# Mask rows of three stacks copied together, and the row-max work of a causal attention dealt 44, 18, 18, 16

**Profile.** How to read it: one execution, slowest core, us unless ns; L and a number is a source line. 1 busy time by engine, 2 the same in 40 slices (tenths; PEclk the granted TensorE clock), 3 DMA queues, 4 the chain that set the end, 5 groups by cost and what they waited for, 6 DMA issues and landing times.

```text
span 170.3 us, 3550 instructions; the slowest of 8 cores (164.8 to 170.3 us)
## 1 busy us (share of the span) xinstructions
PE 147.1 (86%) x1328; PEld 97.7 (57%) x1328; DVE 110.8 (65%) x295; ACT 79.6 (47%) x152; POOL 45.8 (27%) x110
## 2 busy tenths in 40 slices
PE   0479989999999999895899929999998899998743
PEld 0369768886576775662455515555665675665321
DVE  3797874674969679576879926889982330045351
ACT  3228796741133251216448306475668665483310
POOL 4475909700030302000222301223223530222000
PEclk9999999999999999999789975999999999999985
DMA  6798864659752541542454774000000000000003
GB/s 146 226 308 283 248 178 123 194 119 272 208 149 67 136 78 18 159 119 75 126 61 58 183 220 171 4 2 4 0 4 2 4 2 4 0 4 0 0 0 123
DMA packets 15928, 17.35 MB, mean 102 GB/s; under 512 B 2656, under 2 KB 12384, under 8 KB 15656
## 3 DMA queue, kind: packets, MB, share of 16 engines
q1 hardware_dynamic: 15912, 17.14, 37.7%
HBM read 7.93 MB, written 0.52 MB: 50 GB/s over the span
## 4 chain that ended last, share of the span: by engine, by line
PE 64%; DVE 17%; ACT 9%; DMA 4%; POOL 2%; issue 2%; SPq 0%; DVEq 0%; ACTq 0%; POOLq 0%
PE banks L961 11%; PE banks L1063 10%; PE banks L1016 10%; PE banks L1048 8%; PE banks L1020 8%; DVE junk L755 5%; PE banks L1071 4%; PE banks L1023 3%; DMA qs<-mt 3%; DVE rest L801 2%; DVE mx L758 2%; ACT split L565 2%; PE banks L922 2%; ACT pt L649 2%; DMA ks<-in_x 2%
## 5 line engine op out<-in xcount | busy, mean ns | idle before, releaser
L649 ACT ACTIVATE pt<-banks 128x512 f32<-128x512 f32 (+3 forms) x72 | 41.2, 599 | 29.7 <-PE banks L1048 29.0
L755 DVE CUSTOM_DVE_ANT_0 junk<-banks,strip 128x512 bf16<-128x512 f32 x64 | 42.6, 685 | 5.3 <-PE banks L961 5.1
L961 PE MATMUL banks<-ks,qs 96*128 96x512 bf16 x96 | 37.4, 407 | 3.2 <-DVE mx L755 2.3
L524 POOL TENSOR_SCALAR_AFFINE_SELECT pt<-pt 32x128 f32<-32x128 f32 x64 | 19.6, 309 | 67.7 <-ACT pt L649 67.0
L1048 PE MATMUL banks<-qs,ks 106*128 106x128 bf16 (+7 forms) x288 | 28.7, 226 | 4.4 <-DMA qs<-mt 3.3
L1048 PEld LDWEIGHTS banks<-qs,ks 106*128 106x128 bf16 x288 | 21.5, 101 | 16.1 <-issue 5.4
L758 DVE TENSOR_REDUCE mx<-banks 128x1 f32<-128x512 f32 x32 | 22.0, 687 | 5.9 <-PE banks L961 5.8
L1063 PE MATMUL banks<-pt,vg 128*32 128x128 f32 (+7 forms) x576 | 24.4, 288 | 0.6 <-POOL pt L524 0.6
L961 PEld LDWEIGHTS banks<-ks,qs 96*128 96x128 bf16 x96 | 9.3, 100 | 18.9 <-DVE mx L755 9.2
L495 POOL TENSOR_TENSOR w_lo<-ks,w_hi 128x512 fp32r<-128x512 f32 x8 | 10.3, 1285 | 30.0 <-ACT w_hi L549 30.0
L1063 PEld LDWEIGHTS banks<-pt,vg 128*32 128x32 f32 x576 | 13.3, 112 | 7.6 <-issue 2.6
(11 more groups left out here) (95 smaller groups left out, 186.0 us busy)
## 6 DMA issues: line engine op xcount, KB each, us to landing
ks<-split SPq DMA_DIRECT2D x48, 128.0 KB, 2.4
ks<-in_x SPq DMA_DIRECT2D x8, 256.0 KB, 6.2
qs<-split SPq DMA_DIRECT2D x24, 64.0 KB, 2.0
ks<-in_wk SPq DMA_DIRECT2D x4, 256.0 KB, 6.7
ks<-in_wq SPq DMA_DIRECT2D x4, 256.0 KB, 5.6
ks<-in_wv SPq DMA_DIRECT2D x1, 1024.0 KB, 9.7
wo_sb<-in_wo SPq DMA_DIRECT2D x1, 1024.0 KB, 6.8
ks<-k_rows SPq DMA_DIRECT2D x4, 160.0 KB
```

The costliest lines, as they stand in the source:

```text
L524: pool.affine_select(out=blk, in_=blk, compare_op=ALU.is_ge, fill=0.0, base=0, pattern=[[0, HG], [1, OWN]], channel_multiplier=-1).then_in ...
L649: act.activation(dst, src, ACT.Exp, scale=Q_SCALE).then_inc(s_exp, 1)
L755: dve.tensor_tensor_reduce(junk[:, AT[x] % RING, :], ring_bank(x), strip[:, :], 1.0, LOW, ALU.add, ALU.max, dst).then_inc(s_emptied, 1)
L961: pe.matmul(bank, qs[0:TERMS, t, j, i * P:(i + 1) * P], ks(t)[0:TERMS, j, c * CH:(c + 1) * CH], start=True, stop=True).then_inc(s_filled, 1)
```

**Timings so far.**

| what | value |
|---|---|
| median of the runs | 171.79 us |
| profiled execution, slowest core (7) | 170.3 us span |
| spans of the eight cores | 164.8 to 170.3 us |
| TensorE busy | 147.1 us (86%) |
| VectorE busy | 110.8 us (65%) |
| ScalarE busy | 79.6 us (47%) |
| max unit on VectorE, masked (line 755) | 64, mean 685 ns |
| max unit on VectorE, plain (line 758) | 32, mean 687 ns |
| idle of line 1048 (scores) until DMA qs<-mt | 3.3 us of its 4.4 |
| chain that ended last | TensorE 64%, VectorE 17%, ScalarE 9%, DMA 4% |

**Computes.**

```python
x: (2, 1024, 512); 32 heads of 16; 8 experts of rank 16
n = layernorm(x)
q, k, v = n @ Wq.T + bq, n @ Wk.T + bk, n @ Wv.T + bv          # per head
att = softmax(where(causal, q @ k.T / sqrt(16), -inf)) @ v
x = x + att @ Wo.T + bo
n = layernorm(x)
p = softmax(n @ router_w.T + router_b); w = gates of the top 2, normalised
y = x + ((n @ A_e) * w_e) @ B_e * 8/16, summed over the experts e
```

**Modification.**

- The last two projections change places: K of stack 3, second half, is now before V of the last token tile.
- The number of max units of stacks 1, 2 and 3 that are done before the steps of the round ahead was 16 each and is now 20, 14 and 8. In the projections there are then 44 units (40 before), in round 0 18 (24), in round 1 18 (24), in round 2 16 (8), over its first 11 steps instead of its first 7. The max rows of stack 3 move from step 41 to step 45; round 3 starts with step 48.
- The mask rows of stacks 1, 2 and 3 are copied by one pair of DMAs instead of three.
- The two DMAs of stack 1's max rows are issued right behind them, ahead of the wait for the end of the projections and of the loads of `xq` and `bo`.
- VectorE empties all but the last max unit of a projection before it takes that projection's first remainder (`rest_1`), where it had emptied half between `rest_1` and `part_3`, and the other half behind.

```diff
-        ("k", 3, 0), ("v", 5, 0), ("v", 6, 0), ("q", 3, 0), ("v", 7, 0), ("k", 3, 1)]
+        ("k", 3, 0), ("v", 5, 0), ("v", 6, 0), ("q", 3, 0), ("k", 3, 1), ("v", 7, 0)]
...
-LAST_UNITS = TT - 1
-EARLY = 16
+LAST_UNITS = TT + 3
+
+EARLY = (NU, 20, 14, 8)
...
-ROOMS = {9: 6, 10: 6, 11: 2, 12: 5, 13: 3, 14: 2, 15: 2, 16: 6, 17: 1, 18: 6, 19: 3}
+ROOMS = {9: 6, 10: 6, 11: 2, 12: 5, 13: 3, 14: 2, 15: 3, 16: 6, 17: 1, 18: 4, 19: 7}
...
-            def mask_rows(t):
-                sp.dma_start(ks(t)[MASK_ROW:ROWS], k_rows[:, :].unsqueeze(1).to_broadcast([TT + MROWS, HT, L])).then_inc(s_rows[t], 16)
-                sp.dma_start(qs[MASK_ROW:MAX_ROW, t, :, :],
-                             q_rows[:, :].unsqueeze(1).to_broadcast([TT, HT, NQ])).then_inc(s_rows[t], 16)
+            def mask_rows(t0, t1):
+
+                k_all = stacks[MASK_ROW:ROWS, t0:t1, :, :].rearrange("p t j l -> p (t j) l")
+                q_all = qs[MASK_ROW:MAX_ROW, t0:t1, :, :].rearrange("p t j n -> p (t j) n")
+                sp.dma_start(k_all, k_rows[:, :].unsqueeze(1).to_broadcast([TT + MROWS, (t1 - t0) * HT, L])).then_inc(s_rows[t0], 16)
+                sp.dma_start(q_all, q_rows[:, :].unsqueeze(1).to_broadcast([TT, (t1 - t0) * HT, NQ])).then_inc(s_rows[t0], 16)
...
-            for t in range(1, NT):
-                mask_rows(t)
+            mask_rows(1, NT)
+            load_max_rows(sp, 1)
 
             sp.wait_ge(s_proj, NPROJ)
...
             sp.dma_start(bo_row[:, :], bo.to_broadcast([P, D])).then_inc(s_xq, 16)
-            load_max_rows(sp, 1)
             sp.dma_start(wo_sb[:, :, :], wo).then_inc(s_wo, 16)
...
                 items = AFTER_PROJ[u]
-                half = len(items) // 2
+                ahead = max(0, len(items) - 1)
+                for x in items[:ahead]:
+                    empty(x)
                 if PROJ[u][0] != "v":
                     rest_1(u)
-                for x in items[:half]:
+                for x in items[ahead:]:
                     empty(x)
                 if u == 6:
                     causal_masks()
                 if PROJ[u][0] != "v":
                     part_3(u)
-                for x in items[half:]:
-                    empty(x)
```

More of the change, by code:

```diff
@@ L180, in ring_schedule @@
     items = [("max unit", 0, v) for v in range(NU)] + [("max unit", 1, v) for v in range(4)]
-    items += [("max rows", 0)] + [("max unit", 1, v) for v in range(4, EARLY)]
+    items += [("max rows", 0)] + [("max unit", 1, v) for v in range(4, EARLY[1])]
     for u in ROOMS:
@@ L185, in ring_schedule @@
     for t in range(NT - 1):
-        items = [("max unit", t + 1, v) for v in range(EARLY, NU)]
+        items = [("max unit", t + 1, v) for v in range(EARLY[t + 1], NU)]
         if t + 2 < NT:
@@ L190, in ring_schedule @@
         if t + 2 < NT:
-            items += [("max rows", t + 1)] + [("max unit", t + 2, v) for v in range(2, EARLY)]
+            items += [("max rows", t + 1)] + [("max unit", t + 2, v) for v in range(2, EARLY[t + 2])]
         else:
@@ L272, in block_kernel @@
         qs = sb("qs", [P, NT, HT, NQ], BF16)
-        stacks = [sb(f"ks{t}", [P, HT, L], BF16) for t in range(NT)]
-        x_in = stacks[2][:, :, :].rearrange("p j l -> p (j l)").bitcast(F32).rearrange("p (i d) -> p i d", i=TT)
-        staged = stacks[3][:, :, :].rearrange("p j l -> p (j l)").bitcast(F32).rearrange("p (i d) -> p i d", d=D)
+        stacks = sb("ks", [P, NT, HT, L], BF16)
+        x_in = stacks[:, 2, :, :].rearrange("p j l -> p (j l)").bitcast(F32).rearrange("p (i d) -> p i d", i=TT)
+        staged = stacks[:, 3, :, :].rearrange("p j l -> p (j l)").bitcast(F32).rearrange("p (i d) -> p i d", d=D)
         w_stage, wv_stage = staged[:, 0:STAGE, :], staged[:, STAGE:STAGE + KC, :]
@@ L318, in ks @@
         def ks(t):
-            return stacks[t][:, :, :]
+            return stacks[:, t, :, :]
         banks = ctx.enter_context(nc.psum_tensor("banks", [P, 8, CH], F32))
@@ L330, in block_kernel @@
         s_moved = [sem(f"parts_in_stack{i}") for i in range(SB)]
-        s_rows = [sem(f"mask_rows_copied{t}") for t in range(NT)]
+        s_rows = [sem("mask_rows_of_first_copied"), sem("mask_rows_of_others_copied")]
         s_mrow, s_y = sem("max_rows_loaded"), sem("y_stored")
@@ L441, in _ @@
             sp.wait_ge(s_masks, 2)
-            mask_rows(0)
+            mask_rows(0, 1)
             load_max_rows(sp, 0)
@@ L1037, in scores_T @@
                     pe.wait_ge(s_mrow, 16 * MROWS * (t + 1))
-                    pe.wait_ge(s_rows[t], 16 * 2)
+                    pe.wait_ge(s_rows[min(t, 1)], 16 * 2)
                 if p >= 2:
```

**Effect.** New time over old: 0.9541, so faster.

| | before | changed |
|---|---|---|
| median | 171.39 us (170.42 to 172.0, 4 runs) | 163.58 us (163.25 to 163.79, 4 runs) |
| ratio, 95% interval | | 0.9541 [0.9502, 0.9579] |
| spans of the eight cores | 164.8 to 170.3 us | 160.1 to 161.2 us |
| TensorE / VectorE busy, core 7 | 147.1 / 110.8 us | 143.5 / 111.0 us |
| round 0 starts, core 7 | 77.46 us | 78.16 us |

The starts are those of the first score matmuls of steps 0, 16, 32 and 48 in TensorE's timeline. Round 0 gives 9.4 us and round 1 3.8 us; round 2 takes 2.2 us back, the part behind it 1.2 us and the projections 0.7 us.

A forecast was written before the change was run, and what follows sets the result against it. TensorE was taken to bound the projections; TensorE, VectorE's max-unit reductions and one plain wait the rounds. Terms -3.3 - 1.4 - 1.5 + 0.8 + 1.0 = -4.4 gave about 167.2 us; stated 167.0 us, range 163.5 to 170.0.

The forecast's parts named there:

- The max rows are issued ahead of the late loads: minus 3.3 us, and 1.4 us of clock.: Start of round 1: TensorE's 3.33 us stall for stack 1's max rows goes, and half the 2.7 us clock loss behind it.
- The half that I counted of the low clock behind the wait: Behind the stall ahead of round 1: clock 0.79 over 13 us costs 2.7 us, of which 1.4 us was expected back.
- V as the last projection needs no cut; of the idle time I take 1.5 us.: First 12.5 us of round 0: no last cut and six fewer units recover 1.5 of 2.35 us TensorE idle time.
- my terms for it (3.3 and 1.5 us): Round 0 and the wait at its end: 3.3 us from earlier max rows, 1.5 us from TensorE idle time.
- TensorE's unit work only moves: 0.8 us among the projections, the rest even, and about 1 us of new wait ahead of round 3.: Dealing of max units: four more in projections cost 0.8 us, rounds balance, stack 3's later max rows add about 1 us.
- the 3.5 us that I took from the transpose of the max rows to their landing: Ahead of round 3: stack 3's max rows need some 3.5 us to land, giving a new wait of about 1 us.
- The fear of the other side: Projections and round 3: banks held up, TensorE stopped over 3 us, low clock, 174 us; slower by over 1%: 0.07.
- the round 0 term: Start of round 0: 1.5 us of the 2.35 us of TensorE idle time expected back.

**Why the time fell, and where the prediction missed.**

**Main cause.** The kernel before lost its time at two places where TensorE stood still and then ran at the low clock: at the start of round 0, around the cut of the last K projection, and at the start of round 1, where it waited for the max rows of stack 1. Two parts of the change clear both: the projection order (K ahead of V at the end) and the place of the two DMAs that carry the max rows.

| what was changed | time, us | ratio to the kernel before |
|---|---|---|
| only the projection order (two runs; two more took 169.1 and 169.3 us) | 164.8 | 0.9648 [0.9534, 0.9762] |
| only the place of the max-row DMAs | 166.6 | 0.9835 [0.9735, 0.9936] |
| these two together | 164.43 | 0.9627 [0.9544, 0.9710] |
| all of the change | 163.58 | 0.9541 [0.9502, 0.9579] |
| all but the projection order | 169.3 | 0.9994 [0.9902, 1.0086] |
| all but the queue (three pairs of copies, max rows behind the loads of `xq` and `bo`) | 167.5 | 0.9882 [0.9731, 1.0032] |

By these numbers the order is the larger part, on two runs only. The gains do not add up, as both parts let the max rows land earlier. In the changed kernel neither can be missed: with either put back, all eight cores waited for the max rows again, up to 3.7 us. The time is that of the slowest core, and in the trace before the three cores that waited longest (3.3 to 4.5 us, the others 0.7 to 1.8 us) are the three slowest.

**"The max rows are issued ahead of the late loads: minus 3.3 us, and 1.4 us of clock."** Right in kind and about right in size. Moved alone, the two DMAs gave 166.6 us: 2.7 us below the kernel before of the same session, 4.8 us below its median in the first. The half that I counted of the low clock behind the wait was too little: the granted clock from 101 to 114 us went from 0.79 to 1.00, by the same estimate all of the 2.7 us. The step was also incomplete: I had the place on the queue decide when they land. In the changed kernel with the order put back they were issued at 84.4 us and landed near 96, behind the mask rows, whose start at 82.3 us hangs on the last K projection. With the rest of the change in place, the order was needed for the wait to go.

**"V as the last projection needs no cut; of the idle time I take 1.5 us."** This is the term that was mis-sized. I left out the clock of that stretch, though its row said 0.86: 1.8 us of 12.5 by the same estimate that I used behind the wait. It also had a cause that I did not see: VectorE stood idle for 2.7 us ahead of the first remainder of that cut (what is left of the projection once ScalarE has taken its first bf16 part), because its program had it ahead of the queued units. The first eight steps of round 0 (median core) took 11.8 us before, 8.2 us with the order and the place of the max rows changed, and 6.85 us with all of the change. They also took 8.2 us in the changed kernel with the projection order put back, so VectorE's new order with the new dealing clears most of this place too, and the order is not the only cure. With the max rows already moved, the order brought another 2.2 us (166.6 to 164.4 us, two sessions); undone in the changed kernel it cost 5.7 us, since it brought the wait for the max rows back with it. Put the other way, round 0 with the wait at its end went from 23.7 to 14.3 us on core 7, where my terms for it (3.3 and 1.5 us) came to 4.8.

**"TensorE's unit work only moves: 0.8 us among the projections, the rest even, and about 1 us of new wait ahead of round 3."** The direction was right, the cost too high. The wait came, at 0.66 us; the 3.5 us that I took from the transpose of the max rows to their landing stood in no row, and in the changed kernel it was 2.9 us (the transpose at 121.38 us, TensorE's release at 124.26 us). The granted clock was 0.79 from 124 to 132 us. But with the old dealing put back the kernel took 162.95 us against 163.58 us, within what two sessions can tell apart: the shorter rounds 0 and 1 (by 2.3 and 1.8 us) were given back by round 2 (2.2 us), a later start of round 0 (1.1 us) and a longer part behind the rounds (1.5 us, with that low clock). The dealing costs 0 to 0.6 us, where I had 1.8 us.

**Not priced at all:** VectorE's emptying ahead of the remainders and the merged copies. The changed kernel with the old dealing differs from the kernel with only the order and the max-row DMAs changed by these and took 162.95 us against 164.43, 1.5 us less, though the intervals of the two ratios (0.9594 and 0.9627) overlap. Of this 1.2 us is there when round 0 starts (77.2 against 78.4 us, median core), which is ahead of the merged copies, so it is most likely VectorE's order; that was read from the traces and not run alone.

**The fear of the other side** (projection banks held up, TensorE stopped over 3 us ahead of round 3) did not come true: the stop was 0.66 us. All in all I forecast 4.8 us less than the 171.8 us before and 7.8 us came. The terms add up to 4.4 us, which gives 167.4 us and not the 167.2 us that I wrote, and the step from there to 167.0 has no term. The measured 163.58 us lies 0.1 us inside the lower end of the range; the sum was short by the round 0 term, by what was not priced and by too high a price for the dealing.

**What to carry to other kernels.**

Ask of a late small transfer not only what is issued ahead of it but what is still draining ahead of it, and trace that back to the compute that releases it; in the changed kernel one projection moved by one place decided whether two 4 KB transfers stopped TensorE for about 3 us. When the producer with the longest hand-over chain (here two trips through ScalarE and VectorE) stands last in a stage, put one that needs no chain behind it, and let the engine that waits on the chain do its queued work first. And look at the granted clock of the stretch behind every wait: in the kernel before the waits of 3.3 to 4.5 us at the start of round 1 made the next eight steps 1.6 to 2.2 us longer than on the four cores that had waited 0.7 to 1.4 us. A long wait cost itself and part of it again, and the cores with the long waits were the slowest.

**What the hardware showed that I had not expected.**

A small DMA can be slow to issue. The two max-row DMAs (4 KB each) take 1.18 us to issue in the kernel before, behind the loads of `xq` and `bo`, 4.49 us in the changed kernel and 7.55 us with the projection order put back, both times straight behind the copies of the mask rows in the queue. Little moves in that time: the view of DMA of the changed kernel (core 7), 78 to 98 us in 40 slices of half a microsecond, and of the kernel before with only the order and the place of the max rows changed (core 5), where three pairs of copies carry the mask rows:

```profile
GB/s 223 184 133 82 78 70 78 70 82 70 78 49 49 49 82 41 61 53 43 43 43 43 49 33 197 238 283 279 135 127 82 111 115 234 234 360 295 377 387 169
```
```profile
GB/s 219 215 211 203 199 217 64 72 88 41 61 39 64 78 82 53 53 47 74 79 67 45 53 49 43 44 16 135 197 373 315 53 25 25 82 29 70 94 115 135
```

In the changed kernel 33 to 82 GB/s moved from 79.5 to 90 us, and up to 387 GB/s behind that, when the loads from HBM ran. The mask rows go to few partitions, 10 in the stack of keys and 8 in that of queries. The Trainium skill, page "DMA: Bandwidth & Descriptors", section "Why a DMA increments its semaphore by 16 and not by 1", says that a transfer uses at most 16 engines, the largest number of them that divides the slowest dimension of both sides; as an estimate from that, 10 for the keys' rows. No run here shows the number of engines, nor that it is what makes these copies slow. Merging the copies did not make them drain faster: the stretch under 90 GB/s lasts 10.5 us with one pair of copies (79.5 to 90 us) and 10.5 us with three (81 to 91.5 us).

TensorE's price of a max unit doubled at the low clock. In the timeline of the kernel before, core 7, two units and one unit behind the wait for the max rows:

```profile
101.98 1.06 PE L961 MATMUL banks<-ks,qs 96*128 96x512 bf16 x2
103.58 0.63 PE L961 MATMUL banks<-ks,qs 96*128 96x512 bf16 x1
```

One more unit adds 1.06 - 0.63 = 0.43 us here. Ahead of the wait, at full clock, two took 0.60 us (at 96.28 us) and one 0.39 us (at 97.42 us), so that one more added 0.21 us. The Trainium skill, page "TensorE: Matmul & The Clock Gate", section "Wait — 56ns, not 53.3ns?", gives 426.7 ns at 1.2 GHz and 215.7 ns at 2.4 GHz for a matmul of 512 columns behind another; the two differences in this trace, 0.43 and 0.21 us, agree.
